# Dispatch stage: each tile copied half by ScalarE and half by VectorE, and the unread product only beside odd tiles

### What is the reference?

```python
grouped = x.reshape(B, g, t, d)                       # t = 32 tokens in a group
logits = jnp.einsum('bgtd,des->bgtes', grouped, controller)
logits = logits + tie
perm = (logits == jnp.max(logits, axis=-3, keepdims=True)).astype(x.dtype)
dispatched = jnp.einsum('bgtd,bgtes->bgesd', grouped, perm)
inner = jax.nn.relu(jnp.einsum('bgesd,desf->bgesf', dispatched, f1) + bias)
intermediate = jnp.einsum('bgesf,esfd->bgesd', inner, f2)
out = jnp.einsum('bgesd,bgtes->bgtd', intermediate, perm)
```

### What was edited?

ScalarE copies groups 0 and 1 of every tile and every permutation; VectorE copies groups 2 and 3 of every tile. TensorE waits for both engines ahead of each tile, and issues the unread product only beside odd tiles. ScalarE's copy of the last batch's transposition (n = 8) also waits for VectorE's half of that tile.

```diff
                 if n >= 0:
-                    need(pe, ("disp_act", "disp_dve")[n % 2], n // 2 + 1)
+                    need(pe, "disp_act", n + 1)
+                    need(pe, "disp_dve", n - 1)
...
-                    dispatch(n)
-                    last = busy(n)
+                    last = dispatch(n)
+                    if n % 2:
+                        last = busy(n)
...
-            for n in range(-2, NT, 2):
-                need(act, "disp_pe0", n // 2 + 2)
+            for n in range(-2, NT):
+                need(act, f"disp_pe{n % 2}", n // 2 + 2)
                 if n >= 0:
-                    last = nc.scalar.copy(dtt[:, n, :, :, :], set4[0][:, :, 0:D].rearrange("p g (k s) -> p k s g", k=KT))
+                    last = nc.scalar.copy(dtt[:, n, :, :, 0:2],
+                                          set4[n % 2][:, 0:2, 0:D].rearrange("p g (k s) -> p k s g", k=KT))
                 if n + 2 < NT:
-                    last = nc.scalar.copy(pt[(n + 2) % 4][:, :], set4[0][:, 0, D:D + P])
+                    last = nc.scalar.copy(pt[(n + 2) % 4][:, :], set4[n % 2][:, 0, D:D + P])
                 last.then_inc(sem("disp_act"), 1)
                 if n == XN:
                     need(act, "logit_pe", B - 2)
+                    need(act, "disp_dve", XN + 1)
...
-            for n in range(-1, NT, 2):
-                need(dve, "disp_pe1", n // 2 + 2)
-                if n >= 0:
-                    last = nc.vector.tensor_copy(dtt[:, n, :, :, :], set4[1][:, :, 0:D].rearrange("p g (k s) -> p k s g", k=KT))
-                if n + 2 < NT:
-                    last = nc.vector.tensor_copy(pt[(n + 2) % 4][:, :], set4[1][:, 0, D:D + P])
-                last.then_inc(sem("disp_dve"), 1)
+            for n in range(NT):
+                need(dve, f"disp_pe{n % 2}", n // 2 + 2)
+                nc.vector.tensor_copy(dtt[:, n, :, :, 2:4],
+                                      set4[n % 2][:, 2:4, 0:D].rearrange("p g (k s) -> p k s g", k=KT))\
+                    .then_inc(sem("disp_dve"), 1)
                 if n == 1:
                     x2_norm(B - 1)
```

More of the change, by code:

```diff
@@ L789, in _ @@
                 last.then_inc(sem(f"disp_pe{n % 2}"), 1)
-            pe.wait_ge(sem("disp_act"), NT // 2 + 1)
-            pe.wait_ge(sem("disp_dve"), NT // 2 + 1)
+            pe.wait_ge(sem("disp_act"), NT + 2)
+            pe.wait_ge(sem("disp_dve"), NT)
             for j in range(-1, NQ // 2):
```

### Where does the old version spend its time?

How to read it: one execution, slowest core, us unless ns; L and a number is a source line. 1 busy time by engine, 2 the same in 40 slices (tenths; PEclk the granted TensorE clock), 3 DMA queues, 4 the chain that set the end, 5 groups by cost and what they waited for, 6 DMA issues and landing times.

```text
span 1416.5 us, 25256 instructions
## 1 busy us (share of the span) xinstructions
PE 1334.9 (94%) x9885; PEld 1003.6 (71%) x9885; DVE 1096.4 (77%) x1627; ACT 713.1 (50%) x1345; POOL 724.0 (51%) x1009
## 2 busy tenths in 40 slices
PE   9765699999999999999999999999999989998888
PEld 4443577777777787878686868686868667767765
DVE  1359998888888888888888888888888874344567
ACT  1353465555555546464646464656555534423455
POOL 0524446555555656464747474747474654340424
PEclk7878899999999999999999999999999999999999
DMA  9451212121212121212222222212222341030412
GB/s 372 163 183 36 80 42 76 52 72 53 72 53 72 53 72 53 72 53 72 63 69 69 58 73 61 72 53 72 57 62 52 82 146 31 1 105 2 152 39 83
DMA packets 57021, 109.85 MB, mean 78 GB/s; under 512 B 9422, under 2 KB 37574, under 8 KB 55750
## 3 DMA queue, kind: packets, MB, share of 16 engines
q1 hardware_dynamic: 39814, 61.64, 14.6%
q0 software_dynamic: 14848, 41.96, 10.4%
q10 hardware_dynamic: 2240, 4.63, 0.9%
HBM read 98.24 MB, written 9.95 MB: 76 GB/s over the span
## 4 chain that ended last, share of the span: by engine, by line
PE 79%; DVE 13%; issue 2%; another core or an unknown queue 2%; POOL 1%; DMA 1%; ACT 1%; SPq 0%; POOLq 0%; DVEq 0%
PE side_bank L379 48%; PE score_bank L379 28%; DVE cand_val L1108 3%; DVE cand_idx L1109 3%; PE score_bank L732 2%; DVE x_sum L1132 1%; DVE dispatchedT L1287 1%; DMA sc_in<-shared_compress 1%; PE side_bank L732 1%; POOL exp L1357 1%; DVE dispatchedT L1264 1%; POOL v_rows L1328 1%; PE side_bank L530 0%; PE score_bank L588 0%
## 5 line engine op out<-in xcount | busy, mean ns | idle before, releaser
L875 ACT COPY score_row<-score_bank 128x512 f32<-128x512 f32 x512 | 299.6, 590 | 170.4 <-PE score_bank L379 101.3
L1328 POOL DMA_INDIRECT v_rows<-in_V,top_idx x256 | 248.1, 969 | 188.6 <-DVE top_idx L1122 106.3
L1108 DVE MAX8 cand_val<-score_row 128x8 f32<-128x2048 f32 x128 | 291.8, 2280 | 57.8 <-ACT score_row L875 55.4
L1357 POOL TENSOR_SCALAR exp<-exp,exp_bound 128x256 f32<-128x256 f32 x512 | 243.7, 492 | 113.0 <-ACT exp L887 111.8
L1109 DVE FIND_INDEX8 cand_idx<-cand_val,score_row 128x8 uint32<-128x2048 f32 x128 | 292.5, 2285 | 0.0
L379 PE MATMUL score_bank<-keysT_hi,qT_hi 128*128 128x512 f32 x512 | 219.0, 428 | 31.1 <-ACT score_row L875 28.2
L379 PE MATMUL score_bank<-keysT_lo,qT_hi 128*128 128x512 f32 x512 | 205.2, 401 | 0.0
L379 PE MATMUL score_bank<-keysT_hi,qT_lo 128*128 128x512 f32 x512 | 204.8, 400 | 0.0
L887 ACT ACTIVATE exp<-side_bank 128x512 f32<-128x512 f32 x256 | 139.0, 595 | 98.5 <-PE side_bank L379 94.2
L379 PEld LDWEIGHTS score_bank<-keysT_hi,qT_hi 128*128 128x128 f32 x512 | 98.2, 192 | 70.1 <-ACT score_row L875 32.1
L379 PE MATMUL side_bank<-qT_heads,kT 64*128 64x256 f32 x1024 | 146.1, 404 | 1.0 <-ACT exp L887 0.8
(11 more groups left out here) (200 smaller groups left out, 2266.0 us busy)
## 6 DMA issues: line engine op xcount, KB each, us to landing
kT<-den_scratch SPq DMA_DIRECT2D x62, 256.0 KB, 4.3
f_quads<-in_f POOLq DMA_DIRECT2D x32, 256.0 KB, 3.5
comp_then_wqkv_raw<-in_comp SPq DMA_DIRECT2D x6, 1024.0 KB, 17.9
xT_by_step<-in_xTs SPq DMA_DIRECT2D x4, 1024.0 KB, 8.8
keysT_raw<-in_KmT ACTq DMA_DIRECT2D x8, 512.0 KB, 13.4
xT_in<-in_xT SPq DMA_DIRECT2D x16, 256.0 KB
x_sum<-in_x SPq DMA_DIRECT2D x32, 128.0 KB, 2.1
ctxT_in<-in_ctxT SPq DMA_DIRECT2D x16, 256.0 KB
```

Of the source, the lines that this page charges most:

```text
L875: nc.scalar.copy(srow[n // PER % 2][:, i * CB:(i + 1) * CB], scb[n % 3]).then_inc(sem("score_evac"), 1)
L1108: own(nc.vector.max(cv[:, tile, cs], srow[g % 2][:, :]))
L1328: pool.indirect_dma_start(out=vg[:, k, :], out_offset=None, in_=V_rows, in_offset=bass.IndirectOffsetOnAxis(ap=i8[:, tile, k:k + 1], axis=0))\
L1357: last = nc.gpsimd.tensor_scalar(ex[i % NEX][:, k, :], ex[i % NEX][:, k, :], ub[:, k, c:c + 1], E_LO, ALU.min, ALU.max)
```

### How fast was the old version?

| what | us |
|---|---|
| median of 3 runs | 1418.1 (1417.98 to 1419.42) |
| the profiled execution | 1418.37 |
| its span | 1416.5 |
| dispatch stage: first product to first expert product | 1259.1 to 1308.7 |
| TensorE busy over the span | 1334.9 |
| one copy of a dispatched tile, ScalarE, 128x1024 | 1.012 |
| the same, VectorE | 1.225 |
| copy of a permutation, 128x128, ScalarE / VectorE | 0.272 / 0.281 |
| a VectorE copy of 128x512 into the same tile in the expert stage | 0.686 |
| VectorE idle before its 16 tile copies, until TensorE | 23.0 |
| ScalarE idle before its 16 tile copies, until TensorE | 37.1 |
| granted TensorE clock, 1240 to 1308.8 | 1.00 |

### What happened to the run time?

The kernel needs nearly the same time, 0.41% less.

The changed kernel took 1413.57 us (median of six runs, 1410.62 to 1414.30) against 1418.51 us for the kernel before (six runs, 1417.98 to 1420.85): ratio 0.9959, interval 0.9947 to 0.9972. Two later comparisons of the same two kernels, on two different chips, gave 0.9933 (0.9916 to 0.9950) and 0.9922 (0.9902 to 0.9941). The profiled execution was the fastest of the six, 1410.62 us, with a span of 1408.8.

A forecast was written before the change was run, and what follows sets the result against it. The prediction took a loop of waits between TensorE and VectorE to bound the dispatch stage. Gains of 7.5, 0.5 and 0.5 us, less 0.5 to 1 us, gave about 8 us off: 1410.0 us, range 1408.0 to 1414.0.

The forecast's parts named there:

- The main cause: Dispatch stage: both copies leave the path and TensorE sets the pace, 2.38 us a pair of tiles against 2.88.
- The sum for the stage: Dispatch stage, 1259 to 1309 us: the gains less the costs of waiting come to about 8 us off.
- 0.50 us for each of 15 pairs: Dispatch loop: each of fifteen full loops of two tiles gets 0.50 us shorter, 7.5 us in all.
- the last copy: End of the dispatch stage: the last tile's copy, which nothing hides, shrinks from 1.23 to 0.69 us, 0.5 us gained.
- the start: Start of the dispatch loop: the odd permutation no longer waits for VectorE's statistics of the last batch, an estimated 0.5 us gained.
- the second wait ahead of each tile and the two places where the last batch passes: Dispatch loop: second semaphore per tile, and last batch's transposition and permutation now stopping both banks, may cost 0.5 to 1 us.
- The copies in time: Dispatch loop: ScalarE is done about 0.9 us after a tile ends, while TensorE works 1.08 or 1.30 us on the next.
- The strongest way to a slower kernel: Dispatch stage: granted clock falls from 1.00 to 1.2 GHz, some 25 us more, 1443 us; held unlikely, slower given 0.06.
- The stages behind start earlier and keep their length: Stages after dispatch: they begin earlier and their lengths do not change.

### Why was the prediction right, and where it fell short?

**The main cause.** Before, an odd tile's copy by VectorE (1.23 us) and the next odd permutation's (0.21 us) lay between one odd tile of TensorE (1.38 us) and the next: 2.88 us a pair in which TensorE had work for 2.60. Halving the tile between ScalarE and VectorE took both copies off that path. That alone brought the pair to 2.60 us and the stage from 49.6 to 43.9 us; dropping the unread products beside even tiles then counted, since TensorE had become the limit, and brought 2.37 us and 40.9 us. Dropped without the halving, the same products left the pair at 2.88 us and the kernel at 1.0012 (1.0001 to 1.0022) of its time. All three profiles of the changed kernel have the stage at 40.9 us, 8.7 less than before.

The Trainium skill says in Perfetto Trace Analysis, Optimizing Scalar/DVE Operations: "If Scalar/Vector aren't saturated, but are causing bubbles on other engines, breaking up instructions may allow work to be completed sooner." This trace agrees: VectorE was busy 26.3 of the stage's 49.6 us and ScalarE 19.2, yet TensorE waited for VectorE at almost every odd tile.

**The sum for the stage.** The forecast was 0.50 us for each of 15 pairs, 7.5 us; it was 0.51, so 7.7. For the last copy it said 0.5 us, and from the last tile's start to the first expert product it was 2.51 us before and 1.98 after: 0.5. For the start it said 0.5 us, and it was more: the second tile began 2.00 us after the first one before and 1.07 after, 0.9. For the second wait ahead of each tile and the two places where the last batch passes it set 0.5 to 1 us against the gain; the rest of the loop beyond its 15 pairs grew from 1.8 to 2.3 us, 0.5. Together 8.7 us, where "about 8" was forecast; the term that was most mis-sized is the start. In most of the loop the second wait costs nothing that shows: tiles take 1.07 and 1.30 us, as products alone account for. Where VectorE has work of the last batch it does. Its half of one even tile came only at 1276.50, behind the logits, and ended at 1277.19; the next even tile began at 1277.51, after a stop of 0.45 us for which the trace names no releaser.

**The copies in time.** ScalarE was to be done 0.9 us after a tile, against 1.08 or 1.30 us of TensorE's next, and it was, though its half took 0.63 us and not 0.59. It was done 0.2 us before the bank was wanted at the tighter of the two places.

**The clock.** The strongest way to a slower kernel, the granted clock at 1.2 GHz in this stage, did not come: it stayed at 1.00, even with no unread product at all, where the kernel took 1408.09 us.

**The step that failed.** "The stages behind start earlier and keep their length" did not hold for the expert stage, which took 46.1, 46.6 and 45.1 us in the three profiles of the changed kernel against 45.0 before. Three things are added up in this:

- The experts run as 16 like steps, and in some of them TensorE stops with nothing that the trace names. With 16 products fewer ahead, the stops fall on the last products of a step, on which all else waits. The last twelve steps took 33.1, 33.4 and 32.6 us, against 31.2 before. With the whole copies and 16 products fewer they took 33.9; with 16 small products put back into the changed kernel, 31.4. So the stops cost 1.4 to 2.2 us.
- The granted clock was 0.66 over the first 5 us of this stage before and 1.00 there in the changed kernel. The part of the stage ahead of those twelve steps took 8.3 us before and 7.0 in the changed kernel, 1.3 less. Whether the change did this is not shown: with the whole copies and 16 products fewer the clock also stayed at 1.00 there, after the same wait of 1.36 us as before.
- In two of the three profiles the clock fell to 0.50 before the stage was over, which lengthened its end by 0.5 and 0.7 us.

**The number.** The median, 1413.57 us, lies 3.6 us above the forecast of 1410.0 and 0.4 us inside the range; the medians of the two later comparisons, 1410.41 and 1409.09, lie close to it. A stage that gained 0.7 us more than forecast and an expert stage 1.1 us longer do not explain the 3.6 us. That the first median still fell within the range is in part luck.

**What stays open.** The first comparison gave 4.9 us, under the 7.7 of its own profiled pair and the 9.3 and 10.6 of the two later ones. In eight profiles of six kernels the dispatch stage began anywhere from 1258.5 to 1262.9 us, though all of them do the same work up to there, and the kernel before ran from 1415.26 to 1423.26 us in 18 runs. In the three profiles of the changed kernel, dispatch and experts together took 86.0 to 87.5 us and collect 61.6 to 63.3, so the start of the dispatch stage spreads more than the two stages that the change moves. Which waits there make it was not looked for, and the five unprofiled runs of the first comparison can't be divided into stages, so what made this comparison smaller is not known.

### What carries over to other kernels?

Where two engines take turns at whole tiles and the producer waits at every second one, look at the loop through the slower copier and not at either engine's busy share: splitting each tile between both shortens the path of every tile, and leaves the producer as the limit. Work of the producer in the shadow of such a wait costs next to nothing until the wait goes, and then most of it (here 0.4 us and then 3.0 of 3.5); so a filler is to be judged again after the wait is removed (here it was worth dropping altogether: without any unread product the stage took 37.6 us against 40.9). A few microseconds won in a stage are proved by that stage's length in the profile, with several profiles, when the rest of the kernel spreads by as much.

### What did the runs show of the hardware that was not expected?

Among the experts TensorE stops in its own stream for 0.2 to 1.35 us with nothing that the trace names but "issue", at places that repeat: the same three steps in all four profiles with 16 unread products fewer, other places in the four others. The longest was in the kernel with whole copies and the even products dropped:

```profile
1324.46 0.37 PE L379 MATMUL score_bank<-hidden,f_quads 32*128 32x128 f32 x1 [1.35 <-issue]
```

The instruction queue moves a packet of some 16 KB every 4 to 7 us there (0.13 MB in 8 packets over the stage), and the stops come at a fixed distance behind such a packet, though not every packet is followed by a stop. In the eight profiles TensorE starts again after each of 20 such stops 2.3 to 2.8 us after a packet began; the line above follows a packet at 1322.06. At the first of the three stretched steps, a packet that began 6.0, 6.3, 6.6 and 7.3 us after the one before it went with a step of 2.99, 3.54, 3.82 and 4.25 us, the last of them with the whole copies. A late supply of instructions is thus the likely reason. The timing is shown, the cause is not: no run changed the supply alone, and what makes a packet late was not looked for.

Around the start of the collect stage the granted clock fell to its lower level in seven of eight profiles (0.57 to 0.70 over its first 5 us). TensorE waits there for 1.39 us, does 32 products, and waits for 1.48 us. In two profiles, both of the changed kernel, the clock fell among those 32 products; in the five others during the second wait or within 0.5 us behind it. In the third profile of the changed kernel it stayed at 1.00, with the same waits, and the stage took 61.6 us in place of 62.8 to 63.3. In the kernel before it also fell over the first 5 us of the experts (0.66); in the changed one it was 1.00 there.

A copy of 128x512 by ScalarE took 0.63 us in the dispatch stage and 0.59 in the expert stage, VectorE's 0.69 in both.
